# An attention kernel's context turned by VectorE instead of TensorE

**Profile.** One profiled execution on the slowest core, in us unless ns is written; L12 is line 12 of the kernel. 1 busy time (PEld: TensorE's weight loads), 2 busy tenths in 40 slices (PEclk: granted clock), 3 DMA queues, 4 the chain that ended last, 5 costly groups with the idle time before them and its releaser, 6 DMA issues.

```text
span 1069.6 us, 25244 instructions
## 1 busy us (share of the span) xinstructions
PE 985.5 (92%) x8241; PEld 615.7 (58%) x8241; DVE 840.0 (79%) x1963; ACT 719.1 (67%) x1566; POOL 422.7 (40%) x829
## 2 busy tenths in 40 slices
PE   5886689999999999999999999999999999999940
PEld 2443456666666666666666666666666666666520
DVE  7997387778888788777878778777788878878666
ACT  4266357777777777777777777777777777777755
POOL 7440344443344333444334333344334433343045
PEclk9899699999999999999999999999999999999975
DMA  7000497677766777767776677767776677667002
GB/s 203 15 0 1 141 277 202 198 206 204 201 202 199 205 203 200 200 199 209 201 203 200 199 208 203 199 198 203 208 202 200 199 203 206 197 201 206 12 1 78
DMA packets 226062, 186.89 MB, mean 175 GB/s; under 512 B 18298, under 2 KB 204302, under 8 KB 225934
## 3 DMA queue, kind: packets, MB, share of 16 engines
q1 hardware_dynamic: 221038, 184.10, 60.2%
q10 hardware_dynamic: 4896, 1.18, 0.5%
HBM read 93.87 MB, written 90.18 MB: 172 GB/s over the span
## 4 chain that ended last, share of the span: by engine, by line
PE 83%; DVE 2%; ACT 1%; POOL 1%; DMA 1%; issue 1%; SPq 0%; ACTq 0%; POOLq 0%
PE bank_c L703 20%; PE bank_a L678 19%; PE bank_b L690 16%; PE bank_j L725 4%; PE bank_j L655 4%; PE bank_j L657 4%; PE bank_j L665 4%; PE bank_j L660 4%; PE bank_j L732 4%; PE bank_j L729 2%; PE bank_j L713 1%; ACT node L187 1%; POOL nb_inv L172 1%; DVE na_stats L141 0%; DMA qs<-parts_scratch 0%
## 5 line engine op out<-in xcount | busy, mean ns | idle before, releaser
L778 ACT ACTIVATE probs<-bank_b 128x512 f32<-128x512 f32 x768 | 457.4, 597 | 244.9 <-PE bank_b L690 244.2
L838 DVE TENSOR_REDUCE neg_max<-bank_a 128x2 f32<-128x512 f32 x768 | 525.7, 686 | 122.3 <-PE bank_a L678 115.6
L678 PE MATMUL bank_a<-ks,qs 112*128 112x256 bf16 x1536 | 299.0, 276 | 6.7 <-DMA qs<-parts_scratch 4.2
L690 PE MATMUL bank_b<-qs,ks 115*128 115x256 bf16 x1536 | 294.4, 273 | 0.3 <-DMA qs<-max_rows 0.2
L703 PE MATMUL bank_c<-probs,values 128*32 128x256 f32 x3072 | 245.2, 391 | 0.2 <-ACT probs L778 0.2
L678 PEld LDWEIGHTS bank_a<-ks,qs 112*128 112x128 bf16 x1536 | 119.0, 98 | 194.9 <-DVE neg_max L838 119.6
L897 POOL TENSOR_TENSOR q_parts<-q_rest,zeros 128x256 bf16<-128x256 f32 x96 | 69.8, 727 | 272.6 <-DVE q_rest L852 272.5
L690 PEld LDWEIGHTS bank_b<-qs,ks 115*128 115x128 bf16 x1536 | 149.8, 98 | 23.1 <-ACT probs L778 2.8
L897 POOL TENSOR_TENSOR k_parts<-k_rest,zeros 128x256 bf16<-128x256 f32 x96 | 70.0, 729 | 200.1 <-DVE k_rest L849 200.1
L703 PEld LDWEIGHTS bank_c<-probs,values 128*32 128x32 f32 x3072 | 60.6, 108 | 85.6 <-issue 79.1
L849 DVE SCALAR_TENSOR_TENSOR k_rest<-bank_j,b_k,k_parts 128x256 f32<-128x256 f32 x96 | 46.4, 484 | 58.6 <-ACT k_parts L787 58.6
(11 more groups left out here) (140 smaller groups left out, 1108.0 us busy)
## 6 DMA issues: line engine op xcount, KB each, us to landing
ks<-parts_scratch SPq DMA_DIRECT2D x96, 448.0 KB, 4.0
qs<-parts_scratch SPq DMA_DIRECT2D x96, 448.0 KB, 3.8
parts_scratch<-k_parts SPq DMA_DIRECT2D x192, 192.0 KB, 2.4
parts_scratch<-q_parts SPq DMA_DIRECT2D x192, 192.0 KB, 2.4
parts_scratch<-k_parts SPq DMA_DIRECT2D x96, 64.0 KB, 2.1
parts_scratch<-q_parts SPq DMA_DIRECT2D x96, 64.0 KB, 2.1
x<-in_L_attn_u SPq DMA_DIRECT2D x8, 256.0 KB, 6.0
out<-node SPq DMA_DIRECT2D x8, 256.0 KB, 2.4
```

The costliest lines, as they stand in the source:

```text
L678: ins = nc.tensor.matmul(bank_a[h % 2][:, t * SEQ:(t + 1) * SEQ], q_[0:STACK, h, t * P:(t + 1) * P], k_[0:STACK, h, :], start=True, stop=True)
L690: ins = nc.tensor.matmul(bank_b[h % 2][:, t * SEQ:(t + 1) * SEQ], k_[:, h, t * P:(t + 1) * P], q_[:, h, :], start=True, stop=True)
L778: nc.scalar.activation(probs[:, h, :], bank_b[h % 2][:, :], ACT.Exp).then_inc(exp_done, 1)
L838: nc.vector.tensor_reduce(neg_max[u % 2][:, h * TILES:(h + 1) * TILES], bank_a[h % 2][:, :].rearrange("p (t k) -> p t k", t=TILES), axis=A ...
```

**Timings so far.**

| what | value |
|---|---|
| median time | 1069.49 us |
| profiled execution: its time / its span | 1071.41 us / 1069.6 us |
| TensorE matmul busy | 985.5 us (92%) |
| VectorE busy | 840.0 us (79%) |
| ScalarE busy | 719.1 us (67%) |
| GpSimd busy | 422.7 us (40%) |
| share of TensorE in the chain that ended last | 83% |
| mean granted TensorE clock | 0.963 |
| GpSimd, one pass over 128x256 (mean) | 0.73 us to a bf16 part, 0.67 us for a subtraction |

**Computes.**

```python
q = ew[c, 0] * (nodes[in_q] @ We[eq] + be[eq])
k = ew[c, 1] * (nodes[in_k] @ We[ek] + be[ek])
v = ew[c, 2] * (nodes[in_v] @ We[ev] + be[ev])
...
qh = (q @ wq).reshape(B, S, H, dh)
...
scores = jnp.einsum('bqhd,bkhd->bhqk', qh, kh) / jnp.sqrt(jnp.asarray(dh, q.dtype))
attn = jax.nn.softmax(scores, axis=-1)
ctx = jnp.einsum('bhqk,bkhd->bqhd', attn, vh).reshape(B, S, d)
return ctx @ wo
...
nodes[c] = act_w[c] * o + q
```

**Change tried.** The two turns of the context are made by VectorE in squares of 32x32, and all four TensorE transposes of the first kind (`t1`), the two of the second (`t2`) and ScalarE's two copies are gone. Turning a square keeps each head's rows within its 32 partitions, so the heads are put in the order of `HEAD` (even heads in the first four slots), and the divided context of two heads fills 32 rows. The bank rotation has six jobs in place of eight. ScalarE now writes q and k out of PSUM in f32, and GpSimd makes all three bf16 parts with four passes in place of two; VectorE's two subtractions are gone. The core of the diff:

```diff
+SQUARES = SEQ // 32
+HEAD = [2 * (i % HALF) + i // HALF for i in range(HEADS)]
...
-        ctx_t = sb("ctx_t", [P, 2, SEQ])
-        recip = sb("recip", [P, TILES * HEADS])
-        ctx_n = sb("ctx_n", [P, TILES, HEADS, DH])
+
+        ctx_q = sb("ctx_q", [P, 2, SQUARES, 32])
+        recip = sb("recip", [P, 2, SQUARES, 1])
+        ctx_n = sb("ctx_n", [P, SQUARES, 2, DH])
...
-        JOBS = {"q": 0, "k": 0, "m": M_LAG, "v": V_LAG, "t1": E_LAG, "qh": 0, "t2": E_LAG, "o": E_LAG}
+        JOBS = {"q": 0, "k": 0, "m": M_LAG, "v": V_LAG, "qh": 0, "o": E_LAG}
...
-                ins = nc.tensor.matmul(bank_a[h % 2][:, t * SEQ:(t + 1) * SEQ], q_[0:STACK, h, t * P:(t + 1) * P],
-                                       k_[0:STACK, h, :], start=True, stop=True)
+                ins = nc.tensor.matmul(bank_a[h % 2][:, t * SEQ:(t + 1) * SEQ], q_[0:STACK, HEAD[h], t * P:(t + 1) * P],
+                                       k_[0:STACK, HEAD[h], :], start=True, stop=True)
...
-                    pe.wait_ge(ctx_drained, u)
+                    pe.wait_ge(ctx_turned, u)
...
-        def pe_context(pe, job, s):
+        def pe_output(pe, s):
             u = s - E_LAG
-            bank_free(pe, job, s)
-            b = bank_of(job, u)
-            if job == "t1":
-                pe.wait_ge(ctx_drained, u + 1)
-                for t in range(TILES):
-                    for half in range(2):
-                        n = 2 * t + half
-                        ins = nc.tensor.transpose(b[:, n * P:(n + 1) * P], ctx_t[:, half, t * P:(t + 1) * P], ident[:, :])
-            elif job == "t2":
-                pe.wait_ge(drained["t1"], u + 1)
-                for t in range(TILES):
-                    ins = nc.tensor.transpose(b[:, t * P:(t + 1) * P], ctx_n[:, t].rearrange("p h e -> p (h e)"), ident[:, :])
-            else:
-                pe.wait_ge(drained["t2"], u + 1)
-                ins = nc.tensor.matmul(b[:, 0:SEQ], w_o[:, u // BATCH, :], ctx_nt[:, :], start=True, stop=True)
-            ins.then_inc(written[job], 1)
+            bank_free(pe, "o", s)
+            pe.wait_ge(ctx_ready, u + 1)
+            nc.tensor.matmul(bank_of("o", u)[:, 0:SEQ], w_o[:, u // BATCH, :], ctx_nt[:, :], start=True, stop=True).then_inc(written["o"], 1)
...
-                if h == 4 and exists(e):
-                    pe_context(pe, "t1", s)
...
-                    if exists(e):
-                        pe_context(pe, "t2", s)
...
-                    pe_context(pe, "o", s)
+                    pe_output(pe, s)
...
-        def act_hi(act, job, u):
+        def act_evict(act, job, u):
             act.wait_ge(written[job], u + 1)
-            if u >= 2:
-                saved_wait(act, job, u - 2)
-            src = bank_of(job, u)[:, 0:SEQ]
-            dst = parts[job][u % 2][:, 0, :]
+            if u >= 1:
+                act.wait_ge(lo_ready[job], u)
+            src, dst = bank_of(job, u)[:, 0:SEQ], rest[job][:, :]
             if job == "k":
                 ins = nc.scalar.activation(dst, src, ACT.Identity, bias=b_k[:, u // BATCH:u // BATCH + 1])
             else:
                 ins = nc.scalar.activation(dst, src, ACT.Copy)
-            ins.then_inc(hi_ready[job], 1)
+            ins.then_inc(drained[job], 1)
...
-                if h == 3 and exists(e):
-                    act.wait_ge(pv_done, 2 * e + 2)
-                    if e >= 1:
-                        act.wait_ge(written["t1"], e)
-                    nc.scalar.copy(ctx_t[:, :, :].rearrange("p a q -> p (a q)"), bank_c[:, :]).then_inc(ctx_drained, 1)
-                if h == 7 and exists(e):
-                    act.wait_ge(written["t2"], e + 1)
-                    if e >= 1:
-                        act.wait_ge(written["o"], e)
-                    nc.scalar.copy(ctx_nt[:, :], bank_of("t2", e)[:, 0:SEQ]).then_inc(drained["t2"], 1)
...
-            nc.vector.tensor_reduce(neg_max[u % 2][:, h * TILES:(h + 1) * TILES],
+            nc.vector.tensor_reduce(neg_max[u % 2][:, HEAD[h] * TILES:(HEAD[h] + 1) * TILES],
...
-        def dve_rest(dve, job, u):
-            dve.wait_ge(hi_ready[job], u + 1)
-            if u >= 1:
-                dve.wait_ge(lo_ready[job], u)
-            src = bank_of(job, u)[:, 0:SEQ]
-            dst, hi = rest[job][:, :], parts[job][u % 2][:, 0, :]
-            if job == "k":
-                ins = nc.vector.scalar_tensor_tensor(out=dst, in0=src, scalar=b_k[:, u // BATCH:u // BATCH + 1], in1=hi,
-                                                     op0=ALU.add, op1=ALU.subtract)
-            else:
-                ins = nc.vector.tensor_tensor(dst, src, hi, ALU.subtract)
-            ins.then_inc(drained[job], 1)
-
         def dve_step(dve, s):
-            p, w, a, b, e = s, s - V_LAG, s - A_LAG, s - B_LAG, s - E_LAG
+            w, a, e = s - V_LAG, s - A_LAG, s - E_LAG
             for h in range(HEADS):
                 dve_last(dve, (s, h))
                 if exists(a):
                     dve_max(dve, a, h)
-                if h == 1 and exists(p):
-                    dve_rest(dve, "k", p)
+                if h == 3 and exists(e):
+                    dve.wait_ge(pv_done, 2 * e + 2)
+                    nc.vector.transpose(ctx_q[:, :, :, :].rearrange("p a n c -> p (a n c)"), bank_c[:, :]).then_inc(ctx_turned, 1)
                 if h == 4 and exists(e):
-                    dve.wait_ge(written["t1"], e + 1)
-                    t1 = bank_of("t1", e)[:, :].rearrange("p (m w) -> p m w", w=2 * DH)
-                    nc.vector.reciprocal(recip[:, :].rearrange("p (m o) -> p m o", o=1), t1[:, :, DH:DH + 1]).then_inc(recip_ready, 1)
+                    dve.wait_ge(ctx_turned, e + 1)
+                    nc.vector.reciprocal(recip[:, :, :, :], ctx_q[:, :, :, DH:DH + 1]).then_inc(recip_ready, 1)
                     dve.wait_ge(recip_ready, e + 1)
+                    for i in range(2):
+                        ins = nc.vector.tensor_tensor(ctx_n[:, :, i, :], ctx_q[:, i, :, 0:DH],
+                                                      recip[:, i].to_broadcast([P, SQUARES, DH]), ALU.mult)
+                    ins.then_inc(normed, 1)
+                if h == 5 and exists(e):
+                    dve.wait_ge(normed, e + 1)
                     if e >= 1:
-                        dve.wait_ge(written["t2"], e)
-                    nc.vector.tensor_tensor(ctx_n[:, :, :, :].rearrange("p t h e -> p (t h) e"), t1[:, :, 0:DH],
-                                            recip[:, :].rearrange("p (m o) -> p m o", o=1).to_broadcast([P, TILES * HEADS, DH]),
-                                            ALU.mult).then_inc(drained["t1"], 1)
-                if h == 5 and exists(p):
-                    dve_rest(dve, "qh", p)
+                        dve.wait_ge(written["o"], e)
+                    nc.vector.transpose(ctx_nt[:, :], ctx_n[:, :, :, :].rearrange("p n a e -> p (n a e)")).then_inc(ctx_ready, 1)
...
         def pool_split(pool, job, u):
+
             pool.wait_ge(drained[job], u + 1)
             if u >= 2:
                 saved_wait(pool, job, u - 2)
-            mid, lo = parts[job][u % 2][:, 1, :], parts[job][u % 2][:, 2, :]
-            nc.gpsimd.tensor_tensor(mid, rest[job][:, :], zeros[:, :], ALU.add).then_inc(mid_ready[job], 1)
+            full = rest[job][:, :]
+            hi, mid, lo = (parts[job][u % 2][:, i, :] for i in range(3))
+            nc.gpsimd.tensor_tensor(hi, full, zeros[:, :], ALU.add).then_inc(hi_ready[job], 1)
+            pool.wait_ge(hi_ready[job], u + 1)
+            nc.gpsimd.tensor_tensor(full, full, hi, ALU.subtract).then_inc(rest_ready[job], 1)
+            pool.wait_ge(rest_ready[job], u + 1)
+            nc.gpsimd.tensor_tensor(mid, full, zeros[:, :], ALU.add).then_inc(mid_ready[job], 1)
             pool.wait_ge(mid_ready[job], u + 1)
-            nc.gpsimd.tensor_tensor(lo, rest[job][:, :], mid, ALU.subtract).then_inc(lo_ready[job], 1)
+            nc.gpsimd.tensor_tensor(lo, full, mid, ALU.subtract).then_inc(lo_ready[job], 1)
```

More of the change, by code:

```diff
@@ L611, in attend @@
         a_written, a_drained, b_written, exp_done = sem("a_written"), sem("a_drained"), sem("b_written"), sem("exp_done")
-        pv_done, ctx_drained = sem("pv_done"), sem("ctx_drained")
+        pv_done, ctx_turned = sem("pv_done"), sem("ctx_turned")
         hi_ready = {"qh": sem("q_hi_ready"), "k": sem("k_hi_ready")}
+        rest_ready = {"qh": sem("q_rest_ready"), "k": sem("k_rest_ready")}
         mid_ready = {"qh": sem("q_mid_ready"), "k": sem("k_mid_ready")}
@@ L618, in attend @@
         max_step, max_ready, max_stacked = sem("max_step"), sem("max_ready"), sem("max_stacked")
-        recip_ready = sem("recip_ready")
+        recip_ready, normed, ctx_ready = sem("recip_ready"), sem("normed"), sem("ctx_ready")
         def exists(u):
@@ L689, in pe_shifted @@
             for t in range(TILES):
-                ins = nc.tensor.matmul(bank_b[h % 2][:, t * SEQ:(t + 1) * SEQ], k_[:, h, t * P:(t + 1) * P], q_[:, h, :],
```

(19 more changed lines are left out.)

**Outcome.** The edit cost 1.3% of the run time.

The changed kernel takes 1082.82 us (median of 4 runs, 1080.96 to 1085.16) against 1069.28 us before: ratio 1.0127, 95% interval 1.011 to 1.0144. It is slower by 13.5 us. The profiled execution has a span of 1078.8 us against 1069.6 us, that is 9.2 us of the difference.

What follows compares the result with a forecast made beforehand. VectorE's in-order queue was expected to bound the kernel: 0.66 us per step saved on TensorE, about 0.25 us returned as a wait, (0.66 - 0.25) x 96 = 39 us gained, hence 1031 us, range 1010 to 1058 us.

Steps and rivals of the forecast that it cites:

- What is taken off TensorE: TensorE's six transposes per step: 0.66 us off its path, 96 x 0.66 = 63 us less if nothing else came to bind.
- Which engine takes over: VectorE was expected as the limit, its in-order work from the maximum of slot 3 delaying slot 0 of the next step.
- The turns: In VectorE's queue: the 512-column turn priced like a maximum (0.69 us), the second like the product over 256 columns (0.42).
- The way to a slower kernel that was named: Big turn takes twice a maximum: queue 0.69 us longer, step about 9.5 us, time about 1097 us; slower overall: 0.14.
- The two products: In VectorE's queue, after the reciprocal: each product priced like one of the values' additions, 0.29 us.
- GpSimd "still fits": GpSimd gets four more passes of about 0.7 us per step, about 7 us in all, which was said to fit.
- The sum of the queue: VectorE's work from the maximum of slot 3: about 4.7 us with overlaps; 5.2 us from slot 3's scores to slot 0.
- the 0.25 us that was forecast for the queue: TensorE's wait per step for VectorE: 5.2 us against TensorE's own 4.97, so about 0.25 of the 0.66 us returns.

**Why the prediction was wrong.**

The prediction was 1031 us, the measured time 1082.82 us. The main cause is a collision: VectorE's second product of each unit has both operands in SBUF and waits for a GpSimd pass that runs at the same moment, so the pair of products takes 1.03 us in place of 0.49. With the reciprocals, one operand of each product, put in PSUM the kernel took 1032.63 us. The step that failed is the term for the two products in the queue of VectorE, which held nothing for what GpSimd does beside them.

- **What is taken off TensorE: right.** The six transposes were put at 0.66 us of the 9.23 us step. With the collision removed (the reciprocals put in PSUM), the step was 8.77 us with TensorE busy for 319.93 of 320 us.
- **Which engine takes over: right, but not where.** VectorE, from the maximum of slot 3 on, was expected to hold back TensorE, and the chain of waits after the change is VectorE's alone from the scores of slot 3 to those of slot 7. It was said that slot 0 of the next step would wait; in the measured chain it is slot 7, which waits for the maximum of slot 5.
- **The turns: right.** The large one was priced like a maximum (0.69 us) and took 0.71 us, the small one at 0.42 us and took 0.43 us. The way to a slower kernel that was named, a large turn of twice that length, did not happen.
- **The two products: wrong, and the main cause.** They were priced at 0.29 us each from an addition that reads PSUM. That is what they take with GpSimd kept away (288 ns each, 0.49 us for the pair). In the changed kernel the pair took 1.03 us, because both of their operands are in SBUF and GpSimd's first pass over q starts at that moment: the first product takes 0.29 us, the pass 0.81 us in place of 0.73, and the second product 0.82 us. This adds 0.54 us to a queue that already sets the step, 96 x 0.54 = 52 us. With the reciprocals put in PSUM, so that each product has one operand in SBUF, the kernel took 1032.63 us; with GpSimd made to wait until the products were done, 1034.51 us. These are 50 and 48 us below the changed kernel.
- **GpSimd "still fits": right as a time, wrong as a reason to leave it out.** It is busy for 224.78 of 320 us, so its passes fit. The prediction asked only whether GpSimd had the time, and not what VectorE would be doing beside it. Before the change VectorE's division read the context from PSUM, so no product in the loop had two operands in SBUF, and the rows of before couldn't show the collision.
- **The sum of the queue: added up wrongly.** VectorE's queue was added up from eleven listed prices (four maxima, the two turns, two additions, the reciprocal and two products). They make 5.3 us, and ten overlaps of 0.08 us leave 4.5 us, not the 4.7 us that was stated. With the reciprocals in PSUM that queue did take about 4.5 us, from 607.46 us (the start of the maximum of slot 3) to 611.96 (the end of that of slot 6). With the same 0.5 us on top, slot 0 of the next step could start after 5.0 us, when TensorE needs 4.97 us itself, so next to no wait would have been forecast. That the kernel without the collision comes so near to 1031 us is therefore in part luck.
- **The fill: left out.** The first unit's sum (its output added to the node) came at 164.48 us in the changed kernel and at 162.09 us before. With 0.07 us more in each of 95 steps between the first and the last unit (6.7 us) this makes up about the 9.2 us between the profiled spans. Why the fill is longer stays open: with the longer split alone, TensorE's transposes kept, the first sum came at 164.60 us (and the kernel took 1074.77 us), but with the turns alone and the short split it came at 166.02 us.

So the two halves of the change are harmful together. Turning by VectorE alone, with the split as before, took 1060.86 us; the split alone 1074.77 us; the kernel before beside them 1070.11 us. By addition the two would be about 1065.5 us (1060.86 + 4.66); together they took 1082.82 us, and without the collision, where the split also takes VectorE's subtractions out of the queue, they are 1032.63 us.

The Trainium skill has this rule on its page "SBUF — State Buffer". By the section "Who interferes with whom", a VectorE instruction with two inputs in SBUF contends with a GpSimd instruction that reads SBUF; by the section "SBUF: two separate sides", whichever of the two starts first holds the shared ports for the whole instruction, and the other is blocked. The trace agrees on what the products lose: 0.82 us for the product that came second, 278 to 289 ns for every product with one operand in PSUM. In the last unit of the changed kernel another GpSimd pass started 0.12 us ahead of the pair, and there the first product was the long one (1.29 us, the second 0.28). On GpSimd's side the trace shows less than a full wait: the pass over q starts 0.22 us before the first product ends, and is only 0.08 us longer.

The 8.77 us step is still 0.20 us above the 8.57 us that TensorE alone would need (9.23 - 0.66). In the kernel with the reciprocals in PSUM the scores of slot 7 start at 611.09 us, when the maximum of slot 5 has just ended (610.35 + 0.68 = 611.03), and the pieces of slot 7, of the output product and of slot 0 are longer by 0.06, 0.07 and 0.06 us than before. The chain of waits has these pieces, with the output product of the step before ahead of them:

```profile
602.94 0.50 PE bank_j L724 x2
...
611.09 0.39 PE bank_a L682 x2
611.49 0.22 PE bank_b L694 x2
611.71 0.50 PE bank_j L724 x2
612.20 0.28 PE bank_a L682 x2
```

A wait for VectorE of this size would be near the 0.25 us that was forecast for the queue, but no run took the rest of the queue away, so it is not shown.

**What to carry to other kernels.**

Before work goes to GpSimd, list the VectorE instructions that will run beside it and count their operands in SBUF: one of two operands in PSUM, or a wait that keeps the two apart, was worth about 50 us of 1083 here. A price read from a row (here 0.29 us, right for a product by itself) holds for what ran beside that row: ask what will run beside the instruction in its new place, and afterwards look at its shortest and longest time and not at its mean alone. When two moves are made at once, ask what each does to the other's price: the halves alone gave -0.8% and +0.4%, the pair +1.3%.

**What the runs showed of the hardware.**

- A product that waits for GpSimd's pass shows no wait and no releaser in the profile (1.2 us idle ahead of 70 products in all); it is a longer instruction (0.82 us for 0.28), and the chain of waits books it as VectorE's work.
- The loss is on both sides: GpSimd's pass was 810 ns beside the products and 730 ns when one operand was in PSUM, or when it waited for the products.
- VectorE turns 512 columns of f32 from PSUM in 707 ns and 256 columns from SBUF in 429 ns, beside 674 ns for a maximum over 512 columns from PSUM.
